# Three key units, then three value units chunk by chunk, at the start of an attention and expert kernel

## The edit

- The first six units are keys 0, 1, 2 and values 0, 1, 2, each in a PSUM bank of its own; banks 2 and 3, which the turned units use too, are among them.
- The three value units advance together, chunk by chunk of the value weights. The first key unit does all three products of a chunk before the next chunk.
- The third context tile is loaded before the value weights, and x between the second and third chunk of these. The norm weights come after all of them.
- Positions and inverse frequencies come in one transfer in place of two, behind the second context tile.
- 25 filling matmuls in place of 9.
- The lists of ScalarE, VectorE and GpSimd are put in an order that goes with this.

```diff
 PROJ = [
-    ("k", 0), ("k", 1), ("v", 0), ("v", 1), ("k", 2), ("k", 3), ("v", 2), ("v", 3), ("q", 0), ("v", 4), ("k", 4),
+    ("k", 0), ("k", 1), ("k", 2), ("v", 0), ("v", 1), ("v", 2), ("k", 3), ("v", 3), ("q", 0), ("v", 4), ("k", 4),
...
+FIRST_BANKS = (4, 5, 0, 1, 2, 3)
+FIRST_TILES = 3
...
-WARM_UP = 9
+WARM_UP = 25
...
-            return ps_p[PROJ.index((kind, i)) % len(ps_p)]
+            n = PROJ.index((kind, i))
+            return banks[:, FIRST_BANKS[n]] if n < len(FIRST_BANKS) else ps_p[n % len(ps_p)]
...
                 load_c(0)
                 for c in range(DC):
                     sp.dma_start(wraw[0][:, c], wk[:, c]).then_inc(wk_loaded[c], 16)
-                sp.dma_start(posi[:, :], pos).then_inc(const_loaded, 16)
-                sp.dma_start(invf[:, :], inv_freq).then_inc(const_loaded, 16)
                 load_c(1)
-                sp.dma_start(nw[:, :, 0, :], normw).then_inc(nw_loaded, 16)
-                for c in range(DC):
+                sp.dma_start(angle_in[:, :], angle_inputs).then_inc(const_loaded, 16)
+                load_c(2)
+                for c in range(2):
                     sp.dma_start(wraw[1][:, c], wv[:, c]).then_inc(wv_loaded[c], 16)
                 sp.dma_start(xres[:, :], x[:, 0]).then_inc(x_loaded[0], 16)
+                for c in range(2, DC):
+                    sp.dma_start(wraw[1][:, c], wv[:, c]).then_inc(wv_loaded[c], 16)
                 sp.dma_start(idt[:, :], ident).then_inc(idt_loaded, 16)
-                load_c(2)
+                sp.dma_start(nw[:, :, 0, :], normw).then_inc(nw_loaded, 16)
                 load_wq(0)
...
                     pe.wait_ge(st_high, 1)
+                    pe.wait_ge(st_low, 1)
                     for c in range(DC):
                         pe.wait_ge(w_high, c + 1)
                         pe.matmul(ps, high[:, c], weights[:, 0, c], start=(c == 0), stop=False)
-                    pe.wait_ge(st_low, 1)
-                    for c in range(DC):
                         pe.matmul(ps, low[:, c], weights[:, 0, c], start=False, stop=False)
                         pe.wait_ge(w_low, c + 1)
                         mm = pe.matmul(ps, high[:, c], weights[:, 1, c], start=False, stop=(c == DC - 1))
                     mm.then_inc(unit_mm, 1)
 
+                def first_values(c):
+
+                    weights = wkv[:, 1]
+                    for i in range(FIRST_TILES):
+                        ps, high, low = bank("v", i), st[:, SLOT[i], 0], st[:, SLOT[i], 1]
+                        pe.wait_ge(w_high, DC + c + 1)
+                        pe.matmul(ps, high[:, c], weights[:, 0, c], start=(c == 0), stop=False)
+                        pe.matmul(ps, low[:, c], weights[:, 0, c], start=False, stop=False)
+                        pe.wait_ge(wv_low[c % 2], c // 2 + 1)
+                        mm = pe.matmul(ps, high[:, c], weights[:, 1, c], start=False, stop=(c == DC - 1))
+                        if c == DC - 1:
+                            mm.then_inc(v_mm, 1)
+
                 def turn(kind, i):
                     u = UNIT[kind, i]
+                    if u < 2:
+                        pe.wait_ge(v_low, u + 2)
...
-                    (project, "k", 1), (project, "v", 0), (project, "v", 1), (turn_x, 0), (project, "k", 2),
-                    (project, "k", 3), (project, "v", 2), (turn_x, 1), (turn, "k", 0), (turn, "k", 1),
-                    (project, "v", 3), (project, "q", 0), (project, "v", 4), (project, "k", 4), (project, "k", 5),
+                    (project, "k", 1), (project, "k", 2), (first_values, 0), (first_values, 1), (first_values, 2),
+                    (turn_x, 0), (first_values, 3), (project, "k", 3), (project, "v", 3), (turn_x, 1),
+                    (turn, "k", 0), (turn, "k", 1), (project, "q", 0), (project, "v", 4), (project, "k", 4), (project, "k", 5),
...
                     (low, 0), (key_weights_low, 0), (key_weights_low, 1), (key_weights_low, 2), (key_weights_low, 3),
-                    (angles, 0, 0, 3), (low, 1), (angles, 0, 3, 4), (value_weights_low, 0), (angles, 0, 4, 6),
-                    (value_weights_low, 2), (angles, 0, 6, 7), (statistics, 0), (angles, 0, 7, 8), (angles, 1, 0, 2),
-                    (cosines, 0), (angles, 1, 2, 4), (normalise_x, 0), (angles, 1, 4, 6), (low, 2), (rotate, "k", 0),
-                    (statistics, 1), (low, 3), (join, "k", 0), (value_low, 0), (rotate, "k", 1), (value_low, 1),
-                    (low, 4), (join, "k", 1), (angles, 1, 6, 7), (angles, 1, 7, 8), (normalise_x, 1),
+                    (low, 1), (angles, 0, 0, 3), (low, 2), (angles, 0, 3, 4), (value_weights_low, 0), (angles, 0, 4, 8),
+                    (angles, 1, 0, 2), (value_weights_low, 2), (statistics, 0), (cosines, 0), (angles, 1, 2, 6),
+                    (normalise_x, 0), (rotate, "k", 0), (statistics, 1), (join, "k", 0), (rotate, "k", 1),
+                    (low, 3), (value_low, 0), (low, 4), (value_low, 1), (join, "k", 1), (angles, 1, 6, 7),
+                    (value_low, 2), (angles, 1, 7, 8), (cosines, 1), (normalise_x, 1),
...
```

More of the change, by code:

```diff
@@ L139, in used_count, with build @@
     return (KT - 1) * g + kt
-def build(nc, x, ctxt, pos, wk, wv, wq, wo, normw, inv_freq, ident, wexp, sw13, sw2, gate, expert_bias, before, out):
+def build(nc, x, ctxt, angle_inputs, wk, wv, wq, wo, normw, ident, wexp, sw13, sw2, gate, expert_bias, before, out):
     with ExitStack() as top:
@@ L171, in build @@
         mhalf = sb("mhalf", [P, REP])
-        posi = sb("posi", [P, KT], I32)
+        angle_in = sb("angle_in", [P, KT + HALF], I32)
         posf = sb("posf", [P, KT])
-        invf = sb("invf", [P, HALF])
+        invf = angle_in[:, KT:].bitcast(F32)
         stats = sb("stats", [P, XB, 6])
@@ L476, in project @@
                     n = PROJ.index((kind, i))
-                    if n >= len(ps_p) and first == 0:
-                        before, j = PROJ[n - len(ps_p)]
+                    if n >= len(FIRST_BANKS) and first == 0:
+                        before, j = PROJ[n - (len(ps_p) if n >= len(FIRST_BANKS) + len(ps_p) else len(FIRST_BANKS))]
                         if before == "v":
@@ L495, in project @@
                     pe.wait_ge(st_high, i + 1)
-                    if (kind, i) == ("v", 0):
-                        pe.wait_ge(w_high, DC * 2)
                     weights = wkv[:, 0 if kind == "k" else 1]
@@ L502, in project @@
                     for c in range(first, last):
-                        if (kind, i) == ("v", 0):
-                            pe.wait_ge(wv_low[c % 2], c // 2 + 1)
                         pe.matmul(ps, high[:, c], weights[:, 1, c], start=False, stop=False)
@@ L934, in _ @@
                     (high, 0), (key_weights_high, 0), (key_weights_high, 1), (key_weights_high, 2),
[L935 to L939, removed]
+                    (key_weights_high, 3), (high, 1), (squares, "k", 0), (high, 2), (value_weights_high, 0),
+                    (value_weights_high, 1), (squares, "k", 1), (normed, "k", 0), (value_weights_high, 2),
+                    (value_weights_high, 3), (sines, 0), (squares, "k", 2), (normed, "k", 1), (high, 3),
+                    (value_high, 0), (high, 4), (value_high, 1), (value_high, 2), (normed, "k", 2), (squares, "k", 3),
+                    (sines, 1), (normed, "k", 3), (high, 5), (turned_high, "k", 0), (turned_high, "k", 1),
                     (value_high, 3), (squares, "q", 0), (value_high, 4), (normed, "q", 0), (high, 6),
@@ L1055, in key_tables @@
                         pool.wait_ge(direct_done, UNIT["k", i - 2] + 1)
+                    if i == 0:
+                        pool.wait_ge(nw_rot, 2)
+                    elif ("k", i) == IN_BANK[0]:
+                        pool.wait_ge(nw_rot, 4)
                     for k, tiles in enumerate(ANGLE_PARTS):
@@ L1113, in _, with turned_norm_weights, backward_norm_weights @@
                 pool.tensor_scalar(minus[:, :], ones[:, :], -1.0, None, ALU.mult).then_inc(made, 1)
[L1114 to L1119, removed]
+                def turned_norm_weights():
+                    pool.wait_ge(nw_loaded, 16)
+                    pool.tensor_scalar(nw[:, :, 1, 0:HALF], nw[:, :, 0, HALF:HD], -1.0, None, ALU.mult).then_inc(nw_rot, 1)
+                    pool.tensor_copy(nw[:, :, 1, HALF:HD], nw[:, :, 0, 0:HALF]).then_inc(nw_rot, 1)
+                def backward_norm_weights():
+                    pool.tensor_copy(nw_back[:, 0:HALF], nw[:, 0, 0, 0:HALF]).then_inc(nw_rot, 1)
+                    pool.tensor_scalar(nw_back[:, HALF:HD], nw[:, 0, 0, HALF:HD], -1.0, None, ALU.mult).then_inc(nw_rot, 1)
                 for step, *what in (
-                    (value_weights_low, 1), (value_weights_low, 3), (rms, "k", 0), (rsqrt, 0), (rms, "k", 1),
-                    (key_tables, 0), (direct, "k", 0), (key_tables, 1), (rsqrt, 1), (direct, "k", 1), (rms, "k", 2),
-                    (rms, "k", 3), (rsqrt, 2), (key_tables, 2), (direct, "k", 2), (key_tables, 3), (query_tables,),
```

(28 more changed lines are left out.)

## What the kernel has to compute

```python
xn = layernorm(x)
kv_in = concatenate([ctx_2048, xn], axis=1)          # 1536 rows, 512 wide
q = rope(rms_norm(xn @ Wq.T, q_norm_w), itok)        # 16 heads of 128
k = rope(rms_norm(kv_in @ Wk.T, k_norm_w), pos)      # 4 key heads of 128
v = kv_in @ Wv.T
x = x + softmax(q @ k.T / sqrt(128)) @ v @ Wo.T
y = layernorm(x)
x = x + silu(y @ sw1.T) * (y @ sw3.T) @ sw2.T + two_best_of_8_experts(y)
```

## Where the time went without the edit

| | before |
|---|---|
| time, median of 3 runs | 239.94 us (239.11 to 240.72) |
| time of the profiled execution | 240.82 us |
| its span, slowest core | 237.6 us (cores 233.1 to 237.6) |
| PE busy | 226.0 us, 95% |
| DVE busy | 175.5 us, 74% |
| ACT busy | 146.7 us, 62% |
| POOL busy | 148.8 us, 63% |
| DMA packets | 6914, of them 1392 under 512 B |

### Its profile

How to read it: one execution, slowest core, us unless ns; L and a number is a source line. 1 busy time by engine, 2 the same in 40 slices (tenths; PEclk the granted TensorE clock), 3 DMA queues, 4 the chain that set the end, 5 groups by cost and what they waited for, 6 DMA issues and landing times.

```text
span 237.6 us, 3536 instructions; the slowest of 8 cores (233.1 to 237.6 us)
## 1 busy us (share of the span) xinstructions
PE 226.0 (95%) x1023; PEld 168.8 (71%) x1023; DVE 175.5 (74%) x305; ACT 146.7 (62%) x421; POOL 148.8 (63%) x154
## 2 busy tenths in 40 slices
PE   7299999999999999999999989999999999999995
PEld 5088875888686858876678856777677767678663
DVE  1296899946959896897898999969994487373422
ACT  5265874686765778757666754593658666554540
POOL 1065979736976758644977779689668998510000
PEclk9769999999999999999999999999999999999999
DMA  5989510620040000002999999915999650000001
GB/s 139 253 147 363 211 44 3 220 88 3 1 177 0 0 3 0 0 0 80 297 248 201 204 176 168 231 59 91 157 147 248 151 117 3 0 0 3 0 1 44
DMA packets 6914, 25.41 MB, mean 107 GB/s; under 512 B 1392, under 2 KB 2032, under 8 KB 4976
## 3 DMA queue, kind: packets, MB, share of 16 engines
q1 hardware_dynamic: 5744, 16.54, 22.7%
q0 software_dynamic: 1152, 8.65, 22.1%
HBM read 33.58 MB, written 0.26 MB: 142 GB/s over the span
## 4 chain that ended last, share of the span: by engine, by line
PE 71%; POOL 8%; DMA 5%; DVE 5%; issue 4%; ACT 3%; SPq 3%; DVEq 0%; ACTq 0%; POOLq 0%
PE banks L501 7%; PE banks L508 7%; PE banks L505 7%; PE banks L492 6%; DMA xres<-in_x 5%; POOL work L1149 4%; PE banks L765 4%; PE banks L662 4%; PE banks L631 4%; PE banks L568 3%; PE banks L592 3%; PE banks L590 3%; PE banks L591 3%; PE banks L628 3%; PE banks L539 3%
## 5 line engine op out<-in xcount | busy, mean ns | idle before, releaser
L1149 POOL TENSOR_TENSOR work<-work_plain,work 128x512 fp32r<-128x512 f32 x48 | 61.6, 1295 | 21.4 <-ACT work L970 15.4
L967 ACT ACTIVATE work_plain<-banks 128x512 f32<-128x512 f32 x48 | 28.8, 601 | 29.9 <-DVE banks L1373 26.1
L1300 DVE TENSOR_REDUCE mx<-banks 128x1 f32<-128x512 f32 (+1 forms) x48 | 31.7, 683 | 6.8 <-PE banks L568 6.8
L970 ACT ACTIVATE work<-banks 128x512 fp32r<-128x512 f32 x48 | 28.9, 601 | 0.0
L1080 POOL TENSOR_TENSOR work_plain<-work_plain 128x512 f32<-128x512 f32 x16 | 23.6, 1478 | 7.5 <-issue 5.2
L1366 DVE TENSOR_TENSOR banks<-banks,work_plain 128x512 f32<-128x512 f32 x39 | 26.9, 690 | 1.1 <-ACT work_plain L967 0.7
L501 PE MATMUL banks<-work 128*128 128x512 f32 x92 | 26.7, 406 | 0.0
L505 PE MATMUL banks<-work 128*128 128x512 f32 x92 | 25.2, 390 | 0.0
L508 PE MATMUL banks<-work 128*128 128x512 f32 x92 | 25.2, 390 | 0.0
L1071 POOL TENSOR_TENSOR rr<-sse,mhalf 128x4 f32<-128x4 f32 x16 | 17.9, 1122 | 10.6 <-ACT sse L888 10.6
L885 ACT ACTIVATE work_plain<-banks 128x128 f32<-128x128 f32 x64 | 17.0, 292 | 11.8 <-PE banks L492 7.1
(11 more groups left out here) (165 smaller groups left out, 496.8 us busy)
## 6 DMA issues: line engine op xcount, KB each, us to landing
kv<-in_wexp POOLq DMA_DIRECT2D x5, 1088.0 KB, 17.3
work_plain<-in_wq SPq DMA_DIRECT2D x4, 1024.0 KB, 8.8
work_plain<-in_wo SPq DMA_DIRECT2D x4, 1024.0 KB, 9.6
q_plain<-in_ctxt SPq DMA_DIRECT2D x8, 256.0 KB, 3.8
work_plain<-in_sw SPq DMA_DIRECT2D x1, 1536.0 KB, 21.0
work<-in_wexp POOLq DMA_DIRECT2D x1, 1088.0 KB, 23.7
kv_plain<-in_wk SPq DMA_DIRECT2D x4, 256.0 KB, 6.1
kv_plain<-in_wv SPq DMA_DIRECT2D x4, 256.0 KB, 7.9
```

The costliest lines, as they stand in the source:

```text
L967: act.activation(p[:, s % RING], ps_s[s % RING], ACT.Exp, scale=SCALE).then_inc(p_done, 1)
L970: act.activation(ph[:, s % RING], ps_s[s % RING], ACT.Exp, scale=SCALE).then_inc(ph_done, 1)
L1149: pool.tensor_tensor(pl[:, s % RING], p[:, s % RING], ph[:, s % RING].bitcast(F32), ALU.subtract)\
L1300: dve.tensor_reduce(mx[:, g % 2, heads[0]:heads[1], c:c + 1].rearrange("p h a -> p (h a)"), ps_m[max_bank(j)][:, 0:count * n].rearrange("p ...
```

## On the chip

About level: a run takes 0.43% more time than it did.

The changed kernel takes 241.21 us (median of 19 runs) against 240.24 us for the kernel before (22 runs), measured beside it: a ratio of 1.0043, 95% interval 1.0023 to 1.0062. It is 0.4% slower.

What follows compares the result with a forecast made beforehand. TensorE, busy in 95% of the span, was taken to bound the kernel. Terms of -3 - 0.5 - 0.5 + 0.5 were summed to about -3.4 us, forecasting 236.5 us, range 234.3 to 239.3.

Steps and rivals of the forecast that it cites:

- The strongest way named against it: Three open value units hold back low parts, VectorE's chain becomes later than TensorE's, value weights 512 KB further back: 241.5 us.
- The first key unit ends 3 us earlier: TensorE's first key unit, with its idle and slow matmuls, was to end near 12.8 us, about 3 us earlier.
- The way to 12.8 us: Fillings end near 8.5 us, six matmuls near 10, last chunk split near 12.5, first key unit ends near 12.8.
- The further 1 us from fewer small transfers: Fewer small transfers ahead of the key weights may add up to 1 us; the sum has -0.5.
- The gain is kept to the end, since TensorE is full behind it: The summed gain of about 3.4 us before about 38 us was to last to the kernel's end, TensorE being full.
- The 0.56 us that TensorE waited there: TensorE's wait before the second turned x tile, which x leaving the queue earlier should cover, along with VectorE's wait.
- x comes earlier and covers VectorE's wait, 0.5 us: x leaves the queue earlier, covering VectorE's wait and TensorE's 0.56 us before the second turned x tile: -0.5 us.
- VectorE's new order costs 0.5 us: VectorE, nearly full to 33 us, has angles and value splits reordered and takes back perhaps 0.5 us.

## Afterwards

### Why the prediction was wrong

It said 236.5 us, 1.5% faster; it is 0.4% slower. The terms as written (3 us and 0.5 us and 0.5 us gained, 0.5 us lost) add up to 3.5 us and not 3.4. The strongest way named against it, at 241.5 us, was a chain over VectorE that becomes later than TensorE's through three open value units and later value weights. Such a chain is what happened. Late value weights are a part of it, no run tested the open units, and its price was given without a sum, so that it came near the measured time is no merit of the working.

**The first key unit ends 3 us earlier: right in size, partly by luck.** Its end moved from 15.13 to 12.86 us in the median, 3.1 us on core 0, the slowest core of the kernel before. There TensorE idled 4.37 us inside the unit, behind its first two matmuls, and went through the other ten at a granted clock of 0.50, that is 1.2 GHz, at 0.43 to 0.47 us a matmul; in the changed kernel core 0 never paused and the clock stayed at 1.00, that is 2.4 GHz, at 0.23 us. The Trainium skill (TensorE: Matmul & The Clock Gate, "Part 1: The HAM clock gate") says that the throttled state is the default and activity releases it; this trace agrees. Two things bring the end forward, and either is enough: with 25 fillings alone in the kernel before it came at 12.6 us, and with the new order and 9 fillings at 12.5. The way to 12.8 us was wrong twice. The fillings were to end near 8.5 us, but by the prediction's own numbers they end near 9.9 (1.66 us until they start, 4.20 for nine, 4 for sixteen more), and on core 0 they ended at 10.2. The last chunk of key weights was to be split near 12.5 us and to end the unit; both its parts were there at 11.0 us, and the unit ended where it did because its twelve matmuls follow the fillings in one piece. The further 1 us from fewer small transfers, booked as 0.5, didn't come: the fourth key chunk's high part started at 10.85 us before and 10.80 after on the same core (core 6). The positions and frequencies stood behind the key weights in the queue already.

**The gain is kept to the end, since TensorE is full behind it: this is the step that failed.** TensorE was 95% busy, but its pace past 20 us was set by the side engines behind x. In the kernel before, the scores start 83.6 to 84.2 us after VectorE's first statistics of x on every core, while the second key unit started at anything from 13.1 to 15.9 us. VectorE went from those statistics (19.84 us on core 0, when x had landed) to the second x tile (32.83) with 0.65 us of idle time:

```profile
19.84 0.69 DVE L1250 BATCH_NORM_STATS2 stats<-xres 128x6 f32<-128x512 f32 x1 [2.48 <-DMA xres<-in_x]
...
24.26 0.69 DVE L1221 TENSOR_TENSOR work<-q_plain,work 128x512 fp32r<-128x512 f32 x1 [0.23 <-ACT work L842]
25.38 0.69 DVE L1278 TENSOR_TENSOR work_plain<-work_plain 128x512 f32<-128x512 f32 x1 [0.42 <-POOL work_plain L1046]
...
32.83 0.54 DVE L1259 TENSOR_SCALAR work_plain<-work_plain,mv,rstd 128x512 f32<-128x512 f32 x1
```

On five of the eight cores x lay there 0.8 to 1.9 us before its statistics, so there VectorE's own list, with its value weights, was the later one. With 25 fillings alone in the kernel before, the first unit ended 2.5 us earlier and the time was the same (ratio 1.0008, 0.9965 to 1.0051). The sign was in the chain of waits of the kernel before, core 0: it went from the landing of x over VectorE and GpSimd to the second x tile, and no matmul of the first unit was on it. The 0.56 us that TensorE waited there was read as a small thing to be gained; it was the mark of the engine that set the pace, and whatever TensorE gains ahead of such a wait comes back as idle time there or earlier.

**x comes earlier and covers VectorE's wait, 0.5 us: failed.** x landed 1.8 us earlier in the median (16.7 against 18.5 us), yet its statistics started at 20.0 us, against 19.6. The new lists put two other things ahead of them: the third context tile, which ScalarE split only after the squares of the first unit (so that the statistics came 7.15 us behind that unit's end on six of eight cores), and the low part of value chunk 2, whose weights now stand behind x in the queue. With ScalarE splitting that tile before the squares, and the two orders of the next paragraph put right, the ratio to the kernel before was 1.0050 (1.0024 to 1.0076), and VectorE stood up to 3.34 us for value weights instead. With the later value weights moved behind x in the lists as well, the statistics started at 17.5 and 17.7 us. That was on chips with a lower clock, and there the scores came only 0.6 us earlier than in the changed kernel, with the statistics 1.9 us earlier: VectorE was then busy for 21.43 of the 24 us from 12 to 36 and TensorE for all of them (core 0).

**VectorE's new order costs 0.5 us: the right kind of term, and too small.** From x's statistics to the second x tile it takes 15.2 us in place of 13.6. Two orders account for it. GpSimd turned the norm weights (1.06 us) in this stretch and no longer in idle time, and the second x tile stood behind cosines whose sine waited for a key norm. With both put right (norm weights loaded and turned early, the tile ahead of the cosines) the stretch was 13.5 us and the distance to the scores 83.54, as before (83.68).

**The main cause, outright:** the change sped up TensorE in a stretch where VectorE, with ScalarE and GpSimd, sets the pace, and its new lists made their part longer. TensorE's 2.3 us came back as waits (2.17 us before the second x tile and 1.65 us between 54 and 60 us on core 0, where it stood 0.56 us before), and the scores start 1.3 us later in the median. The engines take their lists in order: VectorE stood 1.35 us for a sine while the x tile behind it could have gone, and with those two steps swapped the queries started 1.94 us earlier. (The Trainium skill, TensorE: Matmul & The Clock Gate, "Architectural detail", says that ScalarE and VectorE are strictly first in, first out; this trace agrees.) By the next key units only 0.45 us of that was left.

On a chip that granted both kernels less clock (0.90 to 0.93), the same change was 1% faster (0.9901, 0.9875 to 0.9927). In the changed kernel it took no longer there from x's statistics to the scores (84.3 us, at full clock 84.57), as fits a pace set by the side engines. Why the kernel before loses more there was not traced.

Open stays why the kernel with both orders put right is still 0.37% (0.07 to 0.68%) above the kernel before. Its slowest core was the one with the latest statistics of x (21.9 us), which argues for the late value chunk, but no run at full clock took that away.

### What to carry to other kernels

Before crediting a gain ahead of a wait, ask who ends the wait: if the chain of waits comes from another engine and doesn't pass through the stretch that you speed up, the gain becomes idle time, however busy the engine is. Put one mark per stage on the timelines of all cores and look for the pair at a fixed distance; here the scores stood 83.6 to 84.2 us behind x's statistics on eight cores whose first units ended anywhere from 13.1 to 15.9 us. Such a pair names the stretch that sets the pace. It doesn't promise that moving its start moves its end: with x's statistics moved ahead in the lists the distance grew from 84.3 to 85.8 us, on one chip. Data that lands earlier helps only if the engine's list doesn't hold its use behind something that now lands later.

### What was not expected of the hardware

On a chip with a lower clock, stretches with a pause of TensorE went with a higher granted clock, so that the pause cost little. One kernel there was the changed one with x's steps moved ahead of the later value weights in the lists of VectorE, ScalarE and GpSimd (and the two orders and the third tile put right). On core 0 it paused 1.66 us between 36 and 60 us and had a clock of 1.00 there; the changed kernel didn't pause and had 0.90. From the second x tile (34.17 and 34.84 us on core 0) to the scores (103.5 and 104.1) both took the same 69.3 us. In the execution of the first kernel core 1 paused as long and had 1.00 too, three cores that didn't pause had 0.89 to 0.93, but one that paused 0.91 us also had 0.89. The kernel before, at full clock, didn't pause there and had 1.00, so what brings the clock down on one chip and not on the other isn't shown. The windows of the kernel with x's steps moved ahead, core 0:

```profile
12.00:36.00 24.00, 24.00 (x106) 19.85 (x105) 21.43 (x42) 17.09 (x69) 16.70 (x20) 0.88 0.58 176
36.00:60.00 24.00, 22.34 (x97) 16.74 (x96) 20.21 (x32) 15.47 (x69) 17.35 (x21) 1.00 0.32 78
```
